# A four-layer graph kernel: the first two attentions in another order on all engines

## The edit

The change reorders instructions of all engines inside `start` and at the beginning of `back(1)`. In the attention of batch 0, ScalarE's `v_scaled(0)` and last row sum come later and the norm of batch 1 earlier; batch 1's transposed x1, g and v are interleaved with the last attention products; the gate's weights are prepared in three separate pieces. In the attention of batch 1 the layer norm of batch 0 starts one mask later, the gate's `sj_step` 2 and 3 come behind the attention, and the adjacency products of batch 0 (`adj_x2_part`) are interleaved otherwise, with the second half of y2 going to `r0` instead of `m7`. Two chunks of `adj_x0` of `back(1)` stand ahead of the y2 projection. No arithmetic is added or removed.

```diff
@@ -143,6 +143,7 @@
         small = sb("small", [P, 5, 8, C])
         rsum, rinv = sb("rsum", [P, 9]), sb("rinv", [P, C])
         junk = att[:].rearrange("p r n -> p (r n)").bitcast(F16)
+        last_junk = u[:].rearrange("p c d -> p (c d)").bitcast(F16)[:, 0:N]
         row_bufs = [t[:].rearrange("p c d -> p (c d)") for t in (pq, u, tmp)]
         row_bufs.append(x2s[:].rearrange("p a c d -> p (a c d)").bitcast(F32))
 
@@ -192,7 +193,7 @@
         def y2_src(b, h):
             if is_first(b, B - 1):
                 return r1[:, half(h)]
-            return r0[:, half(1)] if is_first(b, B - 2) and h == 1 else m7[:]
+            return r0[:, half(1)] if b in (0, B - 2) and h == 1 else m7[:]
 
         def row_links(b):
             return 8 * min(b, 2) + 4 * max(b - 2, 0)
@@ -256,10 +257,10 @@
 
             row_root(0)
             norm_root(0, 0)
+            row_root(1)
+            norm_root(0, 1)
             pool.wait_ge(S["deg_ok"], C)
             inverse_root(dis[:], deg[:]).then_inc(S["dis_ok"], 1)
-            row_root(1)
-            norm_root(0, 1)
             norm_root(1, 0)
             for i in range(1, B - 1):
                 norm_root(2, i - 1)
@@ -314,7 +315,7 @@
 
                 for c in range(first, last_):
                     act.wait_ge(row_in[c], 16)
-                    copy(junk[:, c * N:(c + 1) * N], row_bufs[c % len(row_bufs)], accum_out=deg[:, c:c + 1]).then_inc(S["deg_ok"], 1)
+                    copy(junk[:, c * N:(c + 1) * N] if c < C - 1 else last_junk, row_bufs[c % len(row_bufs)], accum_out=deg[:, c:c + 1]).then_inc(S["deg_ok"], 1)
 
             def bias_rows():
 
@@ -435,27 +436,31 @@
                 v_hi(0, r1)
                 for t in range(C):
                     exponent(0, t)
-                    if t == 0:
-                        v_scaled(0)
-                        degrees(7, 8)
+                    if t == C - 1:
+                        norm(0, 1, xas[1], V_CHUNKS)
                     if t >= 1:
                         p_hi_part(0, t - 1)
-                norm(0, 1, xas[1], V_CHUNKS)
+                    if t == 1:
+                        v_scaled(0)
+                    if t == 5:
+                        degrees(7, 8)
+                x1t_hi(1, r0)
                 p_hi_part(0, C - 1)
-                x1t_hi(1, r0)
                 g_hi(1, r1)
                 v_hi(1, r0)
-                v_scaled(1)
                 for t in range(C):
                     exponent(1, t)
+                    if t == 0:
+                        v_scaled(1)
                     if t >= 1:
                         p_hi_part(1, t - 1)
-                    if t == 1:
+                    if t == 3:
                         norm(1, 0, xas[0], V_CHUNKS)
                         copy_x2(0)
                 p_hi_part(1, C - 1)
                 act.wait_ge(S["p0_mm"], 4)
                 y2_hi(0, 0)
+                x0_hi(2)
 
             def front(i):
                 for t in range(C):
@@ -469,11 +474,12 @@
 
             def back(i):
                 last = i >= 2
+                if last:
+                    act.wait_ge(S["y0_mm"], 2 * (i + 1))
+                    x0_hi(i + 1)
+                y2_hi(i - 1, 1)
                 if not last:
                     bias_rows()
-                act.wait_ge(S["y0_mm"], 2 * (i + 1))
-                x0_hi(i + 1)
-                y2_hi(i - 1, 1)
                 act.wait_ge(S["p2_mm"], i)
                 y0_hi(i + 1, 0, r1[:, half(0)])
                 norm(2, i - 1, x3, V_CHUNKS)
@@ -714,7 +720,7 @@
                     w_ch.link(ts(hi, w, winv[:, j:j + 1], None, ALU.mult))
                     w_ch.mark(stt(lo, w, winv[:, j:j + 1], hi, ALU.mult, ALU.subtract))
 
-            def gate_weights():
+            def gate_range():
 
                 ch = Count(dve, S["wj_c"], 0, 6)
                 ch.link(nc.vector.tensor_reduce(wjp[:, 0:1], wj_bc[:], AX.X, ALU.add, apply_absolute_value=True))
@@ -722,9 +728,16 @@
                 ch.link(ts(wjp[:, 1:2].bitcast(U32), wjp[:, 1:2].bitcast(U32), POW2_MASK, None, ALU.bitwise_and))
                 ts(wjp[:, 3:4], wjp[:, 1:2], 1.0 / (X_UP * SJ_UP), None, ALU.mult)
                 ch.link(nc.vector.reciprocal(wjp[:, 2:3], wjp[:, 1:2]))
+                return ch
+
+            def gate_weights(ch):
+
                 ch.link(ts(wjp[:, 2:3], wjp[:, 2:3], SJ_UP, None, ALU.mult))
                 ch.link(ts(wj_bc[:], wj_bc[:], wjp[:, 2:3], None, ALU.mult))
                 ch.end()
+
+            def l2_coef():
+
                 w_ch.link(ts(c_l2, wpow[:, 3:4], 1.0 / (X_UP * SUM_UP * ADJ_UP * Y2_DOWN), None, ALU.mult))
                 w_ch.mark(ts(c_l2, c_l2, wr_gb[:, 0:1], None, ALU.mult))
 
@@ -847,7 +860,10 @@
                 xa = xas[b % 2]
                 return stt(xa[:, j], av[:, j // 3, o:o + D], rinv[:, j:j + 1], xa[:, j], ALU.mult, ALU.add)
 
-            def sj_step(ch, b, step):
+            def sj_low():
+                tt(one_sj[:, :, 2], sj[:], one_sj[:, :, 1], ALU.subtract)
+
+            def sj_step(ch, b, step, low=True):
 
                 if step == 0:
                     dve.wait_ge(S["ln1_a"], b + 1 + is_first(b, B - 1))
@@ -858,7 +874,8 @@
                     nc.vector.tensor_copy(one_sj[:, :, 1], sj[:])
                 if step == 2:
                     ch.link(tt(tmp[:], xas[b % 2][:], row(wi_bc[:]), ALU.mult))
-                    tt(one_sj[:, :, 2], sj[:], one_sj[:, :, 1], ALU.subtract)
+                    if low:
+                        sj_low()
                 if step == 3:
                     ch.link(nc.vector.tensor_reduce(sig[:], tmp[:], AX.X, ALU.add))
                     ch.link(ts(sig[:], sig[:], wr_gb[:, 1:2], None, ALU.add))
@@ -965,9 +982,11 @@
                 ln_norm(0, 0, xas[0])
                 y0_lo(1, 0, m7[:])
                 x1t_lo(0, r1)
+                wj_ch = gate_range()
                 g_lo(0, r2)
                 y0_lo(1, 1, av[:, 2])
                 v_lo(0, r1)
+                gate_weights(wj_ch)
                 rows = Rows(1)
                 rows.begin()
                 rows.y_half(0, r2)
@@ -976,15 +995,16 @@
                 mask(0, 0)
                 weights_scale(1, slice(3, 5))
                 second_coefs()
+                l2_coef()
                 for t in range(1, C):
                     mask(0, t)
+                    if t == C - 1:
+                        x1t_lo(1, r0)
                     p_lo_part(0, t - 1)
                     if t == 1:
                         rows.stats_half(0)
                         rows.stats_half(1)
                         rows.arg()
-                    if t == 2:
-                        row_scales()
                     if t == 3:
                         rows.residual()
                     if t == 4:
@@ -992,37 +1012,33 @@
                     if t == 5:
                         ln_shift(0, 1)
                         ln_norm(0, 1, xas[1])
-                    if t == 6:
-                        gate_weights()
+                g_lo(1, r1)
                 p_lo_part(0, C - 1)
-                x1t_lo(1, r0)
-                g_lo(1, r1)
+                row_scales()
                 v_lo(1, r0)
                 row_sums(0)
                 for j in range(C):
                     l_ = attention_residual(0, j)
                 l_.then_inc(S["e1a"], 1)
                 mask(1, 0)
-                dve.wait_ge(S["e1a"], 1)
-                ln_begin(1, 0, xas[0])
                 x0_max(2)
                 mask(1, 1)
                 p_lo_part(1, 0)
+                dve.wait_ge(S["e1a"], 1)
+                ln_begin(1, 0, xas[0])
+                mask(1, 2)
+                x0_scale_read(2)
+                p_lo_part(1, 1)
+                x0_scales(2)
                 ln_shift(1, 0)
                 ln_norm(1, 0, xas[0])
-                mask(1, 2)
-                p_lo_part(1, 1)
-                x2_lo(0)
                 mask(1, 3)
                 p_lo_part(1, 2)
-                x0_scale_read(2)
-                x0_scales(2)
+                x2_lo(0)
+                mask(1, 4)
+                p_lo_part(1, 3)
                 sj_ch = Count(dve, S["sj_c"], 0, 5)
                 for k_ in range(2):
-                    sj_step(sj_ch, 0, k_)
-                mask(1, 4)
-                p_lo_part(1, 3)
-                for k_ in range(2, 4):
                     sj_step(sj_ch, 0, k_)
                 mask(1, 5)
                 p_lo_part(1, 4)
@@ -1030,16 +1046,20 @@
                 w_ch.end()
                 mask(1, 6)
                 p_lo_part(1, 5)
+                sj_low()
                 mask(1, 7)
                 p_lo_part(1, 6)
                 p_lo_part(1, 7)
                 y2_lo(0, 0)
+                sj_step(sj_ch, 0, 2, False)
                 l2_ch = Count(dve, S["l2_c"], 0, L2_LINKS)
                 sums_read(0, m7)
                 sums(0)
+                x0_lo(2)
+                sj_step(sj_ch, 0, 3)
                 l2_read(l2_ch, 0, m7)
```

(34 more changed lines are left out.)

## What the kernel has to compute

```python
def layer0(x):   # GNN, rows normalized
    y = (einsum('nm,bmf->bnf', adj, x) + x) @ w0 + b0
    return y / max(norm(y), 1e-12)
def layer1(x):   # attention under the adjacency
    A = (x @ q) @ (x @ k).T / sqrt(128)
    A = exp(tanh(A / 8) * 8) * adj
    return (A / A.sum(-1)) @ x @ v
def layer2(x):   # gate: si + sj + relation
    res = (x @ w_i)[:, :, None] + (x @ w_j)[:, None, :] + adj * w_r + g_b
    return res @ x @ w2 + b2
def layer3(x):   # Chebyshev, K = 3, L = I - D^-1/2 adj D^-1/2
    return relu(x @ W0 + L @ x @ W1 + (2 L @ L - I) @ x @ W2 + b3)
for layer in (layer0, layer1, layer2, layer3):
    x = layernorm(x + layer(x))
```

## Where the time went without the edit

| | before |
|---|---|
| median of 3 runs (lowest, highest) | 685.44 us (684.20, 687.59) |
| profiled execution, its own time | 686.07 us |
| span in its profile | 684.0 us |
| mean granted TensorE clock | 0.985 |
| TensorE busy (PE) | 632.5 us, 92% |
| VectorE busy (DVE) | 588.7 us, 86% |
| ScalarE busy (ACT) | 418.0 us, 61% |
| chain that ended last | PE 59%, DVE 28%, ACT 9%, issue 4% |

### Its profile

One profiled execution on the slowest core, in us unless ns is written; L12 is line 12 of the kernel. 1 busy time (PEld: TensorE's weight loads), 2 busy tenths in 40 slices (PEclk: granted clock), 3 DMA queues, 4 the chain that ended last, 5 costly groups with the idle time before them and its releaser, 6 DMA issues.

```text
span 684.0 us, 17817 instructions
## 1 busy us (share of the span) xinstructions
PE 632.5 (92%) x7574; PEld 484.7 (71%) x7574; DVE 588.7 (86%) x1529; ACT 418.0 (61%) x723; POOL 72.6 (11%) x50
## 2 busy tenths in 40 slices
PE   8896669899999999999999999999999999789894
PEld 4453435579767996679767986779667986449794
DVE  7988879688998898998998898989998889898535
ACT  6979578426693658646693749565793659423412
POOL 0102100002001200012001100021001100111002
PEclk9999987999999999999999999999999999999998
DMA  9610000001000020002000020002000100000102
GB/s 341 232 63 1 1 1 0 2 1 33 2 1 2 2 64 1 2 1 64 1 1 2 2 64 1 2 1 64 1 2 2 31 4 1 1 1 2 33 2 63
DMA packets 12447, 18.76 MB, mean 27 GB/s; under 512 B 592, under 2 KB 9040, under 8 KB 12368
## 3 DMA queue, kind: packets, MB, share of 16 engines
q1 hardware_dynamic: 12368, 17.63, 7.8%
HBM read 13.44 MB, written 4.19 MB: 26 GB/s over the span
## 4 chain that ended last, share of the span: by engine, by line
PE 59%; DVE 28%; ACT 9%; issue 4%; POOL 1%; ACTq 0%; DVEq 0%
PE r L1284 12%; PE r L1286 12%; PE r L1285 12%; DVE p_lo L879 6%; DVE att L874 5%; PE r L1332 5%; ACT att L398 4%; DVE stats L574 2%; PE av L1442 2%; PE r L1290 2%; PE av L1445 2%; PE av L1444 2%; PE m L1284 2%; PE m L1286 2%; PE m L1285 2%
## 5 line engine op out<-in xcount | busy, mean ns | idle before, releaser
L245 POOL TENSOR_TENSOR small<-small,minus_half 128x8 f32<-128x8 f32 (+1 forms) x40 | 68.2, 1709 | 586.0 <-DVE small L601 306.4
L874 DVE TENSOR_TENSOR att<-att,adjT 128x1024 f32<-128x1024 f32 x64 | 78.0, 1219 | 11.9 <-ACT att L400 11.8
L398 ACT ACTIVATE att<-r,coef 128x1024 f32<-128x1024 f32 x64 | 70.4, 1101 | 16.2 <-PE r L1286 15.6
L879 DVE SCALAR_TENSOR_TENSOR p_lo<-p_hi,att 128x1024 f16<-128x1024 f16 x64 | 77.9, 1218 | 0.0
L1284 PE MATMUL r<-xq,a_hi 128*128 128x128 f16 x448 | 76.0, 219 | 0.0
L1285 PE MATMUL r<-xq,a_hi 128*128 128x128 f16 x448 | 76.0, 219 | 0.0
L1286 PE MATMUL r<-xq,a_lo 128*128 128x128 f16 x448 | 76.0, 219 | 0.0
L1284 PE MATMUL r<-rs,a_hi 128*128 128x128 f16 x448 | 75.8, 219 | 0.0
L1285 PE MATMUL r<-rs,a_hi 128*128 128x128 f16 x448 | 75.8, 219 | 0.0
L1286 PE MATMUL r<-rs,a_lo 128*128 128x128 f16 x448 | 75.8, 219 | 0.0
L288 ACT ACTIVATE p_hi<-att 128x1024 f16<-128x1024 f32 x64 | 66.8, 1044 | 11.5 <-DVE att L874 11.5
(11 more groups left out here) (400 smaller groups left out, 2128.1 us busy)
## 6 DMA issues: line engine op xcount, KB each, us to landing
adjT<-in_adj_t SPq DMA_DIRECT2D x8, 512.0 KB, 8.2
x<-in_x SPq DMA_DIRECT2D x7, 512.0 KB, 5.2
out<-outb SPq DMA_DIRECT2D x7, 512.0 KB, 3.5
pq<-in_adj SPq DMA_DIRECT2D x2, 512.0 KB, 8.4
u<-in_adj SPq DMA_DIRECT2D x2, 512.0 KB, 9.2
tmp<-in_adj SPq DMA_DIRECT2D x2, 512.0 KB, 9.7
x2s<-in_adj SPq DMA_DIRECT2D x2, 512.0 KB, 9.3
outb<-in_x SPq DMA_DIRECT2D x1, 512.0 KB, 11.4
```

The costliest lines, as they stand in the source:

```text
L245: return nc.gpsimd.tensor_tensor(dst, src, minus_half[:, 0:src.shape[-1]], ALU.pow)
L398: nc.scalar.activation(att[:, s], dst[:], ACT.Tanh, scale=c_tanh).then_inc(S["th"], 1)
L874: tt(att[:, s], att[:, s], adjT[:, t, :], ALU.mult).then_inc(S["pm"], 1)
L879: stt(p_lo[:, s], p_hi[:, s], -LO_UP, att[:, s], ALU.mult, ALU.add).then_inc(S["pl"], 1)
```

## Timing with the edit

The kernel now needs 1.7% less time.

| | before | changed |
|---|---|---|
| median of 4 runs each (lowest, highest) | 686.44 us (684.20, 687.59) | 674.34 us (673.63, 675.26) |
| ratio to before, 95% interval | 1 | 0.9829 (0.9807 to 0.9850) |
| profiled execution, its own time | 686.07 us | 675.26 us |
| span in its profile | 684.0 us | 673.2 us |
| chain that ended last | PE 59%, DVE 28%, ACT 9% | PE 65%, DVE 25%, ACT 5% |

The change makes the kernel 1.7% faster, some 12 us; in the profiled pair it is 10.8 us. The same work is done: three lines of the page after.

What follows compares the result with a forecast made beforehand. The prediction took VectorE as pacing the changed stretch and TensorE from the third batch on. Gains of 2, 4, 3 and 1.3 us make 10.3, less 1.5, about 8.8 us: 676.5 us, range 671.5 to 681.5.

Steps and rivals of the forecast that it cites:

- VectorE sets the pace where the change acts: In the reordered stretch VectorE was taken as the limit, with TensorE busy only 9.54 of 14.90 us, then 10.83 of 12.10.
- That a gain made early stays: From the third batch on TensorE is busy 239.86 of 240 us, so time won before then should stay won.
- First attention 2 us: Batch 0's attention: v scaling and row sums no longer precede the second exponential, gate range fills a VectorE gap; 2 us.
- interleaving with the second 4 us: Batch 1's x1, g, v amid attention products, batch 0's layer norm one mask later; net 4 us after a 1.5 us wait.
- The tail 3 us: End of batch 1's attention: y2's half in its own buffer lets adjacency products fill gaps, despite postponed gate work; 3 us.
- Two chunks of x0's product ahead, 1.3 us: Two adjacency chunks of x0 done ahead of the y2 projection save half of their 2.63 us run, 1.3 us.
- 1.5 us off for a low clock in the second attention: TensorE's long gaps before the second attention's first products stay, so the clock probably falls and delays products; 1.5 us deducted.

## Afterwards

### Why the prediction was right, and where its terms were not

The forecast was 676.5 us, within 671.5 to 681.5, 8.8 us less than the 685.4 us known then. Measured were 674.34 us against 686.44, ratio 0.9829 (0.9807 to 0.9850), about 12 us.

**The main cause.** VectorE and ScalarE, each waiting for the other, set the pace of the first two attentions, and the reordering took waiting out of VectorE's list. VectorE started the last sum of batch 0's second layer at 129.06 instead of 139.38 us, 10.3 us earlier (how much earlier it starts the same instruction is called the lead below); up to that point it was busy 114.28 instead of 114.90 us, so 9.7 us of this are idle time that is gone. A little over half comes from the attentions and the rest from the tail, the end of batch 1's attention with batch 0's adjacency products: with the two attentions reordered and the old tail the kernel took 679.30 us (ratio 0.9900), and with the new tail 674.34 us.

**VectorE sets the pace where the change acts: true only with ScalarE.** In the stretch from 97.9 to 110 us VectorE was busy 8.75 of 12.10 us and ScalarE 11.20. VectorE's wait of 3.2 us there was for an exponential that stood behind batch 0's norm and x2 copy on ScalarE, and ScalarE had waited 4.06 us for VectorE's layer-norm numbers. The remedy, starting the layer norm a mask later, fits this.

**That a gain made early stays: held from 154 to 602 us of the old trace.** The lead of the changed kernel over the old is 9.18 to 9.20 us through five more batches. TensorE leaves nothing there (239.86 of 240 us), and nothing in that part was touched. It did not hold in the 14 us just behind the change, where 1.1 us was lost, nor in the last batch, where 1.6 us was won without any change.

**First attention 2 us, and interleaving with the second 4 us, together 6 us: somewhat small.** Reordering the first attention alone gave 4.3 us. Moving batch 0's layer norm behind the next mask and its ScalarE half from the second to the fourth exponential, with some scores made a step earlier, gave 3.7 us alone. Both together gave 6.6 us with the old tail, and a lead of 7.7 us at the last mask, before the old tail gave some of it back. VectorE's wait of 3.2 us for an exponential vanished as said, and the predicted new wait for the last attention product came, 1.3 us.

**The tail 3 us: about right on the kernel before, more on top of the attentions.** It was worth 2.8 us alone (2.6 us of lead) and 5.0 us on top of the reordered attentions (4.35 us of lead). What the forecast did not have is that the parts hang together: in the kernel before, the old tail's four adjacency products ran at full clock (5.35 us); once the attentions are ahead, TensorE's clock falls in just these products, which take 7.04 us with other engines waiting. The new tail runs them between attention products at full clock. So the 1.7 us of difference can be booked to the tail or to the attentions, but it is won only with both.

**Two chunks of x0's product ahead, 1.3 us: wrong.** Without them the kernel took 673.85 us, with them 674.34 us. The term took TensorE's queue as the limit behind the projection. VectorE was: TensorE was 12.0 us ahead at the projection and waited 2.46 us for a copy of VectorE 11 us later; without the chunks that wait is 1.15 us, and VectorE reaches its last sum after the same time within 0.01 us. Work done ahead on an engine that then waits won nothing here. In the traced executions it even cost: behind the longer wait the clock fell to a mean of 0.54 over 3.7 us and 1.1 us of lead was lost, in the kernel without the chunks neither happened.

**1.5 us off for a low clock in the second attention: wrong place.** The stretch cost nothing where it lay. In one execution full clock came back at 100.5 us and in another at 110 us, and VectorE's next masks started at the same hundredth of a microsecond (102.35, 111.32 us); with 20 additional matmuls in TensorE's gap the clock held until 101 us, and the time was the same (ratio 0.9998). TensorE has slack there, and half clock only eats it. The Trainium skill's "TensorE: Matmul & The Clock Gate", section "HAM oscillation — how this bites in real kernels", puts the price of low clock at half of its duration. By that rule, an estimate, the 12.1 us stretch would have cost 6 us; the traces disagree for this stretch (0 us). They agree in the old tail, where TensorE is waited for: 7.04 us at a mean of 0.76 is, as an estimate, 3.4 us at half clock, and 1.7 us was lost.

**How right the number was, and how much of it was luck.** Counted in lead of the traced pair, the attentions gave 7.7 us instead of 6, the tail 2.6 instead of 3, the chunks nothing up to the last sum instead of 1.3, the low clock in the attention cost nothing instead of 1.5, the one behind the chunks cost 1.1, and the last batch gave 1.6 that the forecast did not have. That makes the 10.8 us between the spans, against 8.8 forecast. The chunks (1.3 us too much) and the clock deduction (1.5 us too much taken off) cancel within 0.2 us, and that is luck: both steps were wrong. The direction and the main terms, the attentions and the tail, rest on a mechanism that the runs bear out.

What stays open: why the clock falls at one such pattern and not at another. A kernel with the clock at 1.00 through all of the second attention and nothing else changed was not obtained; 20 filling matmuls put the fall off by 4 us only. Each kernel was traced in one execution. Whether the chunks cost time in the median is open too.

### What to carry to other kernels

Follow one instruction of the pacing engine at several points through both traces: a lead that is constant shows what a part is worth, and a step in it shows where something is given back. In this case it resolved 0.1 us where run times resolve 1 or 2; but it tells of one execution, and the clock differs between executions. Work moved ahead on an engine pays only if that engine is the one that ends last at the next hand-over; look at the first wait behind the moved work, and at TensorE's clock behind a wait that got longer (here 2.46 instead of 1.15 us). When the parts of a change are taken apart, expect them not to add up where an early gain moves TensorE's low clock to a place at which TensorE is waited for.

### What the runs showed of the hardware

The place of the low clock is not fixed by the work. In the last batch, untouched by every kernel here, the stretch at 0.66 lies at one place in the kernel before and at another in the changed one. Window of the kernel before:

```profile
615.00:620.00 5.00, 5.00 (x61) 4.94 (x59) 3.58 (x12) 1.08 (x5) 0.00 (x0) 0.66 0.00 2
```

And of the changed kernel:

```profile
590.00:595.00 5.00, 5.00 (x30) 2.51 (x28) 4.22 (x9) 0.63 (x1) 0.00 (x0) 0.66 0.00 0
```

The lead stands at 9.18 us until 614 us of the old trace and is 10.82 us from 620 us on: 1.6 us won without any change there, across the 5 us in which the kernel before runs at 0.66. The kernel before with only 20 matmuls added in TensorE's gap shows the same jump (0.20 to 1.82 us) and an early low stretch like the changed kernel's (0.69 from 600 to 605 us), though its median is that of the kernel before. Low clock at 590 us was free and at 615 us was not.

So in the profiled pair 10.3 less 1.1 plus 1.6 makes the 10.8 us between the spans, and a single pair of executions can differ by 1 or 2 us through such places alone. The runs of the kernel before lie in groups near 684.4, 686.0 and 687.6 us, which are about as far apart as this one jump; that they have this cause is not shown, as only one of these executions was traced.
